# The last group of a two-layer graph network: bias rows on TensorE, low parts and edge selects moved, the order of the two last contexts changed

## The chip, the cores and the metric

The kernel runs on the eight NeuronCores of one Trainium2 chip. Each core works alone on 16 of the 128 graphs; nothing is exchanged between the cores. The metric is the device time of the slowest core in microseconds. The kernel before the change takes 353.58 us, the median of three runs (353.44 to 353.68).

The engines are TensorE (PE in the profile), VectorE (DVE), ScalarE (ACT), GpSimd (POOL) and SyncE (SP, which here only issues DMAs). TensorE writes its results to PSUM banks; GpSimd has no instruction here that reads a bank.

## The reference

`x` is 128 graphs of 128 nodes with 384 features, `adj` an adjacency of 0 and 1. Two layers run one after the other on `h = relu(layernorm(x))`; each adds its output to `x`. The change touches the end of the second layer:

```python
u = jnp.einsum('bld,bmd->blm', h, h) / jnp.sqrt(d)
p = jax.nn.softmax(u, axis=-1)
delta = p * adjacency
attn = delta / (jnp.sum(delta, axis=2, keepdims=True) + 1e-10)
h_left = jnp.einsum('bld,ed->ble', h, W_left) + b_left
h_self = jnp.einsum('bld,ed->ble', h, W_self) + b_self
h_right = jnp.einsum('bld,ed->ble', h, W_right) + b_right
attn_left = jnp.where(j > i, attn, 0.0)
attn_right = jnp.where(j < i, attn, 0.0)
diag_a = jnp.diagonal(attn, axis1=1, axis2=2)
ctx = (jnp.einsum('blm,bmd->bld', attn_left, h_left) + diag_a[..., None] * h_self
       + jnp.einsum('blm,bmd->bld', attn_right, h_right))
mu = jnp.mean(ctx, axis=-1, keepdims=True)
var = jnp.mean(jnp.square(ctx - mu), axis=-1, keepdims=True)
x = x + jax.nn.relu((ctx - mu) / jnp.sqrt(var + 1e-12) * gamma + beta)
```

The first layer is of the same build, with two sub-layers (named A and B in the kernel) and learned scores.

## The kernel before

**Tiling.** A core handles its 16 graphs in four groups of four (`G = 4`). `l0_phase` runs the first layer for all groups, keeping TensorE fed by interleaving sub-layer A of one group with B of the group before; its order stands in the list `order`. `l1_phase` then runs the second layer, group by group. Each phase is a block: each engine has its own program, and the engines wait for one another by semaphores only. Nothing is scheduled at run time: the order on each engine is that of the code.

**Split products.** Matrix products are formed from a high part (a cast to fp32r) and a low part (value minus high part), as three matmuls hi*hi, hi*lo, lo*hi (`split_product`, lines 1224 to 1226 in the second layer). So each value that goes into a product needs a cast (ScalarE) and a subtraction.

**The last group before the change.** TensorE forms, graph by graph, the values LEFT, RIGHT and SELF (nine matmuls of 384 columns each) into a ring of four PSUM banks (`pq`), and the context of a graph (six matmuls of 386 columns) one graph behind. `value_order` holds this order. VectorE adds the bias to each value on its way from the bank (`value_out`, line 1394); ScalarE casts the high part (`value_high`, line 1301); GpSimd forms the low part (`value_low`, line 1695). The attention weights: ScalarE takes exponentials (line 1331), VectorE multiplies by two masks (`masked`, lines 1434 and 1435), sums the diagonal (`diagonal`, line 1440) and forms the low parts (`context_low`, line 1448). When a context lands, VectorE adds the diagonal part (`context_out`, line 1403), takes mean and variance (`last_variance`, lines 1529 to 1542), centres and multiplies by gamma (`last_centre`, line 1546); GpSimd raises to the power -1/2 (`last_inverse`, line 1730); VectorE scales and adds beta (`last_end`, line 1561). Relu and the residual run on ScalarE and GpSimd for graphs 0 and 1 (lines 1366 and 1743), and on VectorE in one instruction for graphs 2 and 3 (`last_residual`, line 1567). Each finished graph is stored by a DMA of its own; the very last is issued by ScalarE (line 1372).

In the same stretch the group before is being finished: GpSimd multiplies by gamma and adds beta (`before_affine`, lines 1736 and 1738), VectorE adds the residual (lines 1454 and 1553).

**The end of the first layer.** At its end TensorE forms six products `pt` of 512 columns (`project`) through a ring of three PSUM banks (`pp`). Each is cast by ScalarE (`pt_high`, line 458) and read again by VectorE (`pt_low`, line 636), which frees the bank; between them both engines split the weights of the second layer (`weights_high`, line 510, and `weights_low`, line 681).

## Time and profile before

| | before |
|---|---|
| time, median of three runs | 353.58 us |
| time of the profiled execution | 354.24 us |
| span of its slowest core (core 1) | 352.5 us |
| spans of the eight cores | 350.8 to 352.5 us |
| granted TensorE clock, mean per core | 0.982 to 0.990 |
| busy share PE / DVE / ACT / POOL | 93% / 76% / 48% / 61% |

The span is the time from the first to the last instruction on the slowest core; the time of the same execution is 1.7 us longer. Instructions are named in the trace by engine, line, operation and tile (`l_pq` is the second layer's bank ring), with the idle time before them and what ended it in brackets. The busy share is an average over the span: in most of it TensorE is the busy engine, in the last 30 us others are.

### The profile page before, as it was taken

Reading aid. Unit: us, or ns where it says so; the run is one execution under the profiler, and the core shown is the slowest. Engines: PE = TensorE matmul, PEld = TensorE weight load, DVE = VectorE, ACT = ScalarE, POOL = GpSimd, SP = SyncE. Lnnn points to the kernel's source line nnn. Section 1 sums busy time; section 2 is a strip of 40 time slices with the busy share of each in tenths; the row PEclk is TensorE's granted clock in tenths of the full one; section 3 lists DMA queues with packets and bytes.
Section 4 is the critical chain, followed back from the end, with each engine's and each line's share of the span. In section 5 each row is a group of like instructions: output and inputs, shape, how many; then the busy total and the mean of one; then the engine's idle time right before and its main releaser. Section 6 shows DMA issues by size and latency. Waiting matters only on the chain. (4 is left out here: it accounts for less than half of the span.)

```text
span 352.5 us, 5271 instructions; the slowest of 8 cores (350.8 to 352.5 us)
## 1 busy us (share of the span) xinstructions
PE 329.4 (93%) x1893; PEld 303.9 (86%) x1893; DVE 267.5 (76%) x572; ACT 169.2 (48%) x329; POOL 214.4 (61%) x252
## 2 busy tenths in 40 slices
PE   6998999999999999999999999889999999998860
PEld 6787989989989989989988989889989999997860
DVE  3765776737565768856878876938999889999997
ACT  1545462635438334538461785475506705716120
POOL 3132653511740893824876534549958998998984
PEclk9999999999999999999999999999999999999995
DMA  7895280020470000067100462031264000250213
GB/s 160 228 202 142 67 231 3 1 60 3 125 136 2 1 0 2 2 174 221 60 1 0 136 166 75 0 119 32 89 164 137 3 28 1 92 178 0 91 67 113
DMA packets 26570, 29.19 MB, mean 83 GB/s; under 512 B 1328, under 2 KB 26288, under 8 KB 26544
## 3 DMA queue, kind: packets, MB, share of 16 engines
q1 hardware_dynamic: 26400, 28.65, 29.4%
q8 instruction: 15, 0.25, 0.3%
q10 hardware_dynamic: 144, 0.20, 0.2%
q14 instruction: 11, 0.09, 0.1%
HBM read 23.34 MB, written 5.51 MB: 82 GB/s over the span
## 5 line engine op out<-in xcount | busy, mean ns | idle before, releaser
L636 DVE TENSOR_TENSOR pt_lo<-pp,pt_hi 128x512 fp32r<-128x512 f32 x48 | 32.6, 685 | 29.7 <-ACT pt_hi L458 29.5
L907 POOL TENSOR_TENSOR val_lo<-val,val_hi 128x384 fp32r<-128x384 f32 x31 | 30.2, 980 | 38.1 <-ACT val_hi L465 37.5
L458 ACT CAST pt_hi<-pp 128x512 fp32r<-128x512 f32 x48 | 28.1, 586 | 52.4 <-PE pp L354 52.4
L1224 PE MATMUL l_pq<-kept_w_hi,ht_split 128*128 128x384 f32 x144 | 49.3, 342 | 0.8 <-DVE l_val L1394 0.6
L1225 PE MATMUL l_pq<-kept_w_lo,ht_split 128*128 128x384 f32 x144 | 48.4, 336 | 0.0
L1226 PE MATMUL l_pq<-kept_w_hi,ht_split 128*128 128x384 f32 x144 | 48.4, 336 | 0.0
L1695 POOL TENSOR_TENSOR l_val_lo<-l_val,l_val_hi 128x384 fp32r<-128x384 f32 x32 | 32.6, 1042 | 2.6 <-ACT l_val_hi L1301 2.6
L880 POOL TENSOR_TENSOR m_right<-adj_n,after 128x512 f32<-128x512 f32 x8 | 10.5, 1312 | 37.5 <-DMA adj_n<-in_adj 37.5
L465 ACT CAST val_hi<-val 128x384 fp32r<-128x384 f32 x32 | 16.1, 514 | 31.9 <-DVE val L649 31.6
L1224 PEld LDWEIGHTS l_pq<-kept_w_hi,ht_split 128*128 128x128 f32 x144 | 27.1, 188 | 2.1 <-DVE l_val L1394 2.1
L1225 PEld LDWEIGHTS l_pq<-kept_w_lo,ht_split 128*128 128x128 f32 x144 | 27.1, 188 | 0.0
L1226 PEld LDWEIGHTS l_pq<-kept_w_hi,ht_split 128*128 128x128 f32 x144 | 27.1, 188 | 0.0
L915 POOL TENSOR_TENSOR eu<-um 128x512 f32<-128x512 f32 x7 | 10.0, 1432 | 27.1 <-DVE um L661 27.1
L649 DVE TENSOR_TENSOR val<-pq,bias 128x384 f32<-128x384 f32 x32 | 17.0, 551 | 7.3 <-PE pq L354 7.3
L352 PE MATMUL pp<-ht_hi_a,kept_w_hi 128*128 128x512 f32 x54 | 21.3, 394 | 0.0
L354 PE MATMUL pp<-ht_hi_a,kept_w_lo 128*128 128x512 f32 x54 | 21.3, 394 | 0.0
L353 PE MATMUL pp<-ht_lo_a,kept_w_hi 128*128 128x512 f32 x54 | 21.3, 394 | 0.0
L353 PE MATMUL pp<-ht_split,w_hi 128*128 128x512 f32 x54 | 21.1, 390 | 0.0
L354 PE MATMUL pp<-ht_split,w_lo 128*128 128x512 f32 x54 | 21.1, 390 | 0.0
L352 PE MATMUL pp<-ht_split,w_hi 128*128 128x512 f32 x54 | 21.0, 389 | 0.0
L1301 ACT CAST l_val_hi<-l_val 128x384 fp32r<-128x384 f32 x32 | 14.8, 509 | 12.9 <-DVE l_val L1394 12.9
L1394 DVE TENSOR_TENSOR l_val<-l_pq,l_bias 128x384 f32<-128x384 f32 x32 | 16.3, 544 | 2.9 <-PE l_pq L1226 2.9
(232 smaller groups left out, 1054.8 us busy)
## 6 DMA issues: line engine op xcount, KB each, us to landing
xres<-in_x SPq DMA_DIRECT2D x4, 768.0 KB, 7.3
xin<-x_scratch SPq DMA_DIRECT2D x4, 768.0 KB, 6.9
xin<-in_x SPq DMA_DIRECT2D x3, 768.0 KB, 9.1
x_scratch<-xres SPq DMA_DIRECT2D x3, 768.0 KB, 3.6
adj_tr<-in_adj_t SPq DMA_DIRECT2D x8, 256.0 KB, 6.2
adj_n<-in_adj SPq DMA_DIRECT2D x8, 256.0 KB, 7.3
l_xres<-x_scratch SPq DMA_DIRECT2D x2, 768.0 KB, 7.0
out<-l_xres SPq DMA_DIRECT2D x2, 768.0 KB, 4.3
```

Source lines behind the costliest of these rows:

```text
L352: pe.matmul(out, l_hi, r_hi, start=(n == 0), stop=False)
L353: pe.matmul(out, l_hi, r_lo, start=False, stop=False)
L354: mm = pe.matmul(out, l_lo, r_hi, start=False, stop=(n == last))
L458: act.copy(pt_hi[:, m, w, :], bank[:]).then_inc(pt_hi_ready[s], 1)
L636: dve.tensor_tensor(pt_lo[:, m, w, :], bank[:], pt_hi[:, m, w, :].bitcast(F32), ALU.subtract).then_inc(empty, 1)
L649: dve.tensor_tensor(val[:, i, :], bank[:, 0:H], bias[:, s, :], ALU.add).then_inc(empty, 1)
L907: pool.tensor_tensor(val_lo[:, i, 0:H], val[:, i, :], val_hi[:, i, 0:H].bitcast(F32), ALU.subtract).then_inc(val_lo_ready[s], 1)
L1224: pe.matmul(out_ap, l_hi, r_hi, start=(n == 0), stop=False)
L1225: pe.matmul(out_ap, l_hi, r_lo, start=False, stop=False)
L1226: mm = pe.matmul(out_ap, l_lo, r_hi, start=False, stop=(n == last))
L1394: dve.tensor_tensor(out_buf[:, i, 0:H], bank[:, 0:H], bias[:, w, :], ALU.add).then_inc(empty, 1)
L1695: pool.tensor_tensor(val_lo[w][:, i, 0:H], val[w][:, i, :], val_hi[w][:, i, 0:H].bitcast(F32), ALU.subtract).then_inc(val_lo_ready, 1)
```

## The change

It does four things in the last group of the second layer, and needs a preparation in the first.

1. **Bias.** A value's bias is added by one more matmul at its start: `ones` (128x128 of ones) times `bias_rows` (row 0 the high parts of the biases, row 32 the low parts, zeros elsewhere). The banks then hold finished values. ScalarE casts the high part straight from the bank and copies SELF out of it; VectorE forms the low part straight from the bank (`last_low`) in place of GpSimd.
2. **Edges.** In halves of two graphs: VectorE multiplies the exponentials by the unmasked adjacency once (`edges`), ScalarE casts, VectorE forms the low part, and GpSimd picks the upper and lower triangle of both parts and the diagonal by `affine_select` (ten selects of 256 elements). ScalarE sums the diagonal. The two masks of the last group are no longer made by GpSimd in the group before.
3. **Variance.** Three small operations per graph (the softmax sum, its square, times epsilon, plus the variance) go from VectorE to GpSimd, in front of the power: five dependent instructions of 128x1 in place of one.
4. **Order.** VectorE takes both last contexts out of their banks before it centres either; relu and residual of graph 2 go to ScalarE and GpSimd.

The preparation: two more `memset`s at the start, two casts of one row of 1152 elements on ScalarE and one subtraction of such a row on VectorE ahead of the six last `pt` tiles of the first layer. Two semaphores of the weight loads are saved: the weights 3 to 5 of the first layer now share one, and each waits until all three have landed.

```diff
         def loaded_of(n):
 
 
-            return (w_loaded[n - 1], 16) if n < 6 else (w_loaded[n - 4], 32)
+            if n < KC:
+                return w_loaded[n - 1], 16
+            if n < 2 * KC:
+                return w_loaded[2], 16 * KC
+            return w_loaded[n - 2 * KC], 32 if n < 2 * KC + 2 else 16 * (KC + 1)
...
+
+                    act.wait_ge(l1_consts_loaded, 16 * (len(l1_consts) + 1))
+                    act.wait_ge(rows_step, 1)
+                    for row in (slice(0, 1), slice(LOW_ROW, LOW_ROW + 1)):
+                        high = act.copy(kept["bias_rows"][row], kept["l1_consts"][0][row])
+                    high.then_inc(rows_high, 1)
...
             dve.memset(val_lo[:, :, H:HV].bitcast(F32), 0.0).then_inc(consts_set, 1)
+            dve.memset(kept["ones"][:].bitcast(F32), 1.0)
+            dve.memset(kept["bias_rows"][:].bitcast(F32), 0.0).then_inc(rows_step, 1)
...
                     residual(t - 2)
+            def bias_rows():
+                low = slice(LOW_ROW, LOW_ROW + 1)
+
+                dve.wait_ge(rows_high, 1)
+                dve.tensor_tensor(kept["bias_rows"][low], kept["l1_consts"][0][low], kept["bias_rows"][low].bitcast(F32), ALU.subtract)
+
...
-            def values(w, i, table):
+            def values(t, w, i, table):
                 bank, full = open_bank(("val", w, i), table)
                 cut = slice(i * S, (i + 1) * S)
+                if t == groups - 1:
+                    pe.matmul(bank[:, 0:H], kept["ones"][:], kept["bias_rows"][:, w, :], start=True, stop=False)
                 split_product(bank[:, 0:H], [
                     ((ht_hi[:, k, cut], ht_lo[:, k, cut]), (w_hi[w][:, k, :], w_lo[w][:, k, :]))
-                    for k in range(KC)]).then_inc(full, 1)
+                    for k in range(KC)], t < groups - 1).then_inc(full, 1)
 
             def context(t, i, table):
 
-                pe.wait_ge(et_lo_ready, t + 1)
-                pe.wait_ge(val_lo_ready, val_step(t, RIGHT, i))
+                if t < groups - 1:
+                    pe.wait_ge(et_lo_ready, t + 1)
+                    pe.wait_ge(val_lo_ready, val_step(t, RIGHT, i))
+                else:
+                    pe.wait_ge(sides_ready, i // 2 + 1)
+                    for w in (LEFT, RIGHT):
+                        _, _, lowered, use = bank_of(("val", w, i), table)
+                        pe.wait_ge(lowered, use)
                 bank, full = open_bank(("ctx", i), table)
                 split_product(bank[:, 0:HV], [
                     ((et_hi[:, w, i, :], et_lo[:, w, i, :]), (val_hi[w][:, i, :], val_lo[w][:, i, :]))
...
+            def last_iteration(t):
+                table = jobs(t)
+
...
+                def last_high(w, i):
+                    bank, full, _, use = bank_of(("val", w, i), table)
+
+                    act.wait_ge(full, use)
+                    act.copy(val_hi[w][:, i, 0:H], bank[:, 0:H]).then_inc(val_hi_ready, 1)
+
+                def own_out(i):
+                    bank, full, empty, use = bank_of(("val", SELF, i), table)
+
+                    act.wait_ge(full, use)
+                    act.copy(own[:, i, 0:H], bank[:, 0:H]).then_inc(empty, 1)
+
+                def edges_high(part):
+
+                    act.wait_ge(et_masked, t + part + 1)
+                    act.copy(ea_hi[:, HALF[part]], ea[:, HALF[part]]).then_inc(et_hi_ready, 1)
+
+                def diagonals(part):
+
+                    act.wait_ge(diag_picked, part + 1)
+                    for i in range(HALF[part].start, HALF[part].stop):
+                        summed = act.activation(e_diag[:, i, :], e_diag[:, i, :], ACT.Copy, accum_out=diag[:, i:i + 1])
+                    summed.then_inc(diag_ready, 1)
+
...
+                crosses(table)
+                last_high(LEFT, 0)
+                exponentials(0)
+                last_high(RIGHT, 0)
+                exponentials(1)
+                own_out(0)
+                edges_high(0)
+                last_high(LEFT, 1)
+                edges_high(1)
+                last_high(RIGHT, 1)
+
+                act.wait_ge(out_ready, t - 2)
+                before_centre(0)
+                diagonals(0)
+                own_out(1)
+                diagonals(1)
+                before_centre(1)
+                last_high(LEFT, 2)
+                last_high(RIGHT, 2)
+                before_centre(2)
+                own_out(2)
+                last_relu_of(0)
+                last_high(LEFT, 3)
+                before_centre(3)
+                last_high(RIGHT, 3)
+                own_out(3)
+                last_relu_of(1)
+                before_relu()
+                last_relu_of(2)
...
+                def last_low(w, i):
+                    bank, _, empty, _ = bank_of(("val", w, i), table)
+
+                    dve.wait_ge(val_hi_ready, val_step(t, w, i))
+                    dve.tensor_tensor(val_lo[w][:, i, 0:H], bank[:, 0:H], val_hi[w][:, i, 0:H].bitcast(F32),
+                                      ALU.subtract).then_inc(empty, 1)
+
+                def edges(part):
+
+                    dve.wait_ge(e_ready, t + part + 1)
+                    dve.tensor_tensor(ea[:, HALF[part]], e[:, HALF[part]], adj_tr[:, HALF[part]], ALU.mult).then_inc(et_masked, 1)
+
+                def edges_low(part):
+
+                    dve.wait_ge(et_hi_ready, t + part + 1)
+                    dve.tensor_tensor(ea_lo[:, HALF[part]], ea[:, HALF[part]], ea_hi[:, HALF[part]].bitcast(F32),
+                                      ALU.subtract).then_inc(et_lo_ready, 1)
...
             def last_inverse(i):
-
+                table, at = jobs(groups - 1), slice(i, i + 1)
+                _, _, landed, use = bank_of(("ctx", i), table)
+
+                pool.wait_ge(last_q, 1)
+                pool.wait_ge(landed, use)
+                pool.tensor_tensor(q[:, 0, at], q[:, 0, at], c[(groups - 1) % 2][:, i, H:H + 1], ALU.add).then_inc(last_eps, 1)
+                pool.wait_ge(last_eps, 3 * i + 1)
+                pool.tensor_tensor(q[:, 1, at], q[:, 0, at], q[:, 0, at], ALU.mult).then_inc(last_eps, 1)
+                pool.wait_ge(last_eps, 3 * i + 2)
+                pool.tensor_tensor(q[:, 1, at], q[:, 1, at], num[:, N_L1_EPS, 0:1], ALU.mult).then_inc(last_eps, 1)
+                pool.wait_ge(last_eps, 3 * i + 3)
+                pool.wait_ge(last_mv, i + 1)
+                pool.tensor_tensor(q[:, 2, at], q[:, 1, at], mv[END][:, i, 1:2], ALU.add).then_inc(last_var, 1)
                 pool.wait_ge(last_var, i + 1)
-                pool.tensor_tensor(inv[END][:, 3, i:i + 1], q[:, 2, i:i + 1], num[:, RSQRT, 0:1], ALU.pow).then_inc(last_inv, 1)
+                pool.tensor_tensor(inv[END][:, 3, at], q[:, 2, at], num[:, RSQRT, 0:1], ALU.pow).then_inc(last_inv, 1)
...
+            def pick(dst, src, compare, sign):
+                return pool.affine_select(out=dst, in_=src, compare_op=compare, fill=0.0, base=0,
+                                          pattern=[[0, G // 2], [-sign, S]], channel_multiplier=sign)
+
+            def pick_sides(t, part):
+                cut = HALF[part]
+
+                pool.wait_ge(et_hi_ready, t + part + 1)
+                pick(et_hi[:, LEFT, cut], ea_hi[:, cut].bitcast(F32), ALU.is_gt, 1)
+                pick(et_hi[:, RIGHT, cut], ea_hi[:, cut].bitcast(F32), ALU.is_gt, -1)
+
+                pool.wait_ge(et_lo_ready, t + part + 1)
+                pick(et_lo[:, LEFT, cut], ea_lo[:, cut].bitcast(F32), ALU.is_gt, 1)
+                pick(et_lo[:, RIGHT, cut], ea_lo[:, cut].bitcast(F32), ALU.is_gt, -1).then_inc(sides_ready, 1)
+
+            def pick_diagonal(t, part):
+
+                pool.wait_ge(et_masked, t + part + 1)
+                pick(e_diag[:, HALF[part]], ea[:, HALF[part]], ALU.is_equal, 1).then_inc(diag_picked, 1)
```

The first of three places is the row preparation, on ScalarE at the end of the first layer. There it reads, before (`kept_w_hi` is the high part of the second layer's weights, `pt_hi` that of the six last tiles):

```order
L475 CAST eu_hi<-eu 128x512
L458 CAST pt_hi<-pp 128x512
L510 CAST kept_w_hi<-ht 128x1152
L458 CAST pt_hi<-pp 128x512
L510 CAST kept_w_hi<-c 128x1152
L458 CAST pt_hi<-pp 128x512
```

and after:

```order
L481 CAST eu_hi<-eu 128x512
L583 CAST bias_rows<-l_bias 1x1152 x2
L464 CAST pt_hi<-pp 128x512
L516 CAST kept_w_hi<-ht 128x1152
L464 CAST pt_hi<-pp 128x512
L516 CAST kept_w_hi<-c 128x1152
L464 CAST pt_hi<-pp 128x512
```

Two casts of a row stand in front of the six `pt` tiles; VectorE has its row subtraction, which waits for them, in front of its six subtractions.

The second place is the end of VectorE's program in the last group. Before, from the context of graph 2 on (`l1_c1` is the context, `l1_q` the column of the softmax sum and epsilon, `xres` holds `x` of the last group):

```order
L1403 SCALAR_TENSOR_TENSOR l1_c1<-l1_own,l1_diag,l1_pq2 128x385
L1529 SCALAR_TENSOR_TENSOR l1_q<-l1_z_sum,l1_c1 128x1
L1531 BN_STATS l1_stats1<-l1_c1 128x6
L1534 SCALAR_TENSOR_TENSOR l1_q<-l1_q,num 128x1
L1538 BN_AGGR l1_mv1<-l1_stats1 128x2
L1542 TENSOR_TENSOR l1_q<-l1_q,l1_mv1 128x1
L1546 SCALAR_TENSOR_TENSOR l1_c1<-l1_c1,l1_mv1,l1_gamma 128x384
L1403 SCALAR_TENSOR_TENSOR l1_c1<-l1_own,l1_diag,l1_pq3 128x385
```

and the same stretch to the end, after:

```order
L1509 SCALAR_TENSOR_TENSOR l1_c1<-l1_own,l1_diag,l1_pq2 128x385
L1634 BN_STATS l1_stats1<-l1_c1 128x6
L1637 BN_AGGR l1_mv1<-l1_stats1 128x2
L1509 SCALAR_TENSOR_TENSOR l1_c1<-l1_own,l1_diag,l1_pq3 128x385
L1634 BN_STATS l1_stats1<-l1_c1 128x6
L1637 BN_AGGR l1_mv1<-l1_stats1 128x2
L1642 SCALAR_TENSOR_TENSOR l1_c1<-l1_c1,l1_mv1,l1_gamma 128x384 x2
L1657 SCALAR_TENSOR_TENSOR l1_c1<-l1_c1,l1_inv1,l1_beta 128x384 x2
L1663 SCALAR_TENSOR_TENSOR xres<-l1_c1,xres 128x384
```

The three operations on `l1_q` are gone from VectorE, centring comes after both contexts, and one residual of two is left.

The third place is the end of GpSimd's program. Before (`l1_zc0` is the group before, `l1_inv1` the power, `xin` holds its `x`):

```order
L1695 TENSOR_TENSOR l1_val_lo1<-l1_val1,l1_val_hi1 128x384
L1736 TENSOR_TENSOR l1_zc0<-l1_zc0,l1_gamma 128x384
L1738 TENSOR_TENSOR l1_zc0<-l1_zc0,l1_beta 128x384
L1743 TENSOR_TENSOR xres<-xres,l1_c1 128x384
L1730 TENSOR_TENSOR l1_inv1<-l1_q,num 128x1
L1743 TENSOR_TENSOR xres<-xres,l1_c1 128x384
L1730 TENSOR_TENSOR l1_inv1<-l1_q,num 128x1
L1750 TENSOR_TENSOR xin<-xin,l1_zc0 128x384
```

and after, from the second relu-and-residual addition on:

```order
L1875 TENSOR_TENSOR xres<-xres,l1_c1 128x384
L1853 TENSOR_TENSOR l1_q<-l1_q,l1_c1 128x1
L1855 TENSOR_TENSOR l1_q<-l1_q 128x1
L1857 TENSOR_TENSOR l1_q<-l1_q,num 128x1
L1860 TENSOR_TENSOR l1_q<-l1_q,l1_mv1 128x1
L1862 TENSOR_TENSOR l1_inv1<-l1_q,num 128x1
L1882 TENSOR_TENSOR xin<-xin,l1_zc0 128x384
L1853 TENSOR_TENSOR l1_q<-l1_q,l1_c1 128x1
```

The eight low parts (line 1695) are gone from GpSimd; four more dependent operations stand in front of each power, and `xin` is added between the powers of graphs 2 and 3.

## Rows read from the trace of the kernel before

**Rows 1.** Busy time of each engine in two stretches; columns: stretch, length, engines, clock

```profile
320.00:325.00 5.00, 3.80 (x22) 3.48 (x21) 5.00 (x11) 3.54 (x6) 4.03 (x4) 1.00 0.00 0
340.00:345.00 5.00, 1.30 (x6) 1.00 (x6) 4.85 (x10) 1.49 (x3) 4.83 (x6) 0.85 0.04 15
```

**Rows 2.** TensorE in order of time: start, duration, engine, line, operation, idle before

```profile
325.34 0.44 PE L1224 MATMUL l_pq<-l_val_hi,l_et_hi 128*128 128x386 f32 x1 [1.53 <-DVE l_et_lo L1448]
...
340.71 0.41 PE L1224 MATMUL l_pq<-l_val_hi,l_et_hi 128*128 128x386 f32 x1 [1.10 <-issue]
...
341.49 0.34 PE L1225 MATMUL l_pq<-l_val_lo,l_et_hi 128*128 128x386 f32 x1
341.67 0.34 PE L1226 MATMUL l_pq<-l_val_hi,l_et_lo 128*128 128x386 f32 x1
```

**Rows 3.** VectorE and ScalarE's queue in order of time, the last instructions

```profile
349.59 0.56 DVE L1567 SCALAR_TENSOR_TENSOR xres<-l_c,xres 128x384 f32<-128x384 f32 x1
350.19 0.37 ACTq L1372 DMA_DIRECT2D out<-xres  x1
```

**Rows 4.** VectorE and GpSimd in order of time, at 301 and at 326 us

```profile
301.26 1.75 DVE L1454 SCALAR_TENSOR_TENSOR l_xres<-l_zc,l_xres 128x1536 f32<-128x1536 f32 x1
301.80 1.26 POOL L1641 TENSOR_TENSOR l_inv<-l_inv,l_mv 128x4 f32<-128x4 f32 x1
...
326.11 1.01 POOL L1736 TENSOR_TENSOR l_zc<-l_zc,l_gamma 128x384 f32<-128x384 f32 x1
326.14 2.60 DVE L1454 SCALAR_TENSOR_TENSOR l_xres<-l_zc,l_xres 128x1536 f32<-128x1536 f32 x1
...
327.20 2.41 POOL L1738 TENSOR_TENSOR l_zc<-l_zc,l_beta 128x384 f32<-128x384 f32 x1
```

**Rows 5.** VectorE's groups by form from 200 us on: count, busy us, mean ns

```profile
L1440 DVE SCALAR_TENSOR_TENSOR l_e_diag<-l_e,adj_diag,ident 128x128 f32<-128x128 f32 x16 | 10.0, 661 | 0.0
L1394 DVE TENSOR_TENSOR l_own<-l_pq,l_bias 128x384 f32<-128x384 f32 x16 | 8.6, 547 | 1.0 <-PE l_pq L1226 1.0
...
L1546 DVE SCALAR_TENSOR_TENSOR l_c<-l_c,l_mv,l_gamma 128x384 f32<-128x384 f32 x4 | 2.4, 607 | 0.0
L1542 DVE TENSOR_TENSOR l_q<-l_q,l_mv 128x1 f32<-128x1 f32 x4 | 2.3, 584 | 0.4
...
L1534 DVE SCALAR_TENSOR_TENSOR l_q<-l_q,num 128x1 f32<-128x1 f32 x4 | 1.5, 374 | 0.0
```

**Rows 6.** GpSimd's groups by form from 200 us on

```profile
L1142 POOL TENSOR_TENSOR l_zc<-l_zc,l_gamma 128x384 f32<-128x384 f32 x8 | 7.9, 1016 | 0.0
...
L1702 POOL TENSOR_SCALAR_AFFINE_SELECT l_m_lr<-l_adj_tr 128x512 f32<-128x512 f32 x8 | 5.2, 677 | 0.7 <-DMA l_adj_tr<-in_adj_t 0.7
...
L1730 POOL TENSOR_TENSOR l_inv<-l_q,num 128x1 f32<-128x1 f32 x4 | 2.9, 716 | 1.2 <-DVE l_q L1542 1.0
...
L1658 POOL TENSOR_TENSOR l_q<-l_q 128x4 f32<-128x4 f32 x3 | 0.6, 197 | 0.0
```

**Rows 7.** The end of the first layer, three engines in order of time

```profile
204.11 0.58 ACT L458 CAST pt_hi<-pp 128x512 fp32r<-128x512 f32 x1
204.59 1.16 ACT L510 CAST kept_w_hi<-ht 128x1152 fp32r<-128x1152 f32 x1
...
205.00 0.68 DVE L636 TENSOR_TENSOR pt_lo<-pp,pt_hi 128x512 fp32r<-128x512 f32 x1
205.78 1.36 DVE L681 TENSOR_TENSOR kept_w_lo<-ht,kept_w_hi 128x1152 fp32r<-128x1152 f32 x1
...
207.62 0.39 PE L352 MATMUL pp<-ht_hi_a,w_hi 128*128 128x512 f32 x1
```

**Rows 8.** The start of the first layer: the third of the three weights, and its readers

```profile
31.96 1.16 ACT L510 CAST w_hi<-ht 128x1152 fp32r<-128x1152 f32 x1
35.38 1.88 DVE L624 SCALAR_TENSOR_TENSOR ht_lo_a<-pp,ht_hi_a 128x512 fp32r<-128x512 f32 x3
39.24 0.40 PE L352 MATMUL pp<-ht_hi_a,kept_w_hi 128*128 128x512 f32 x1
```

191 lines of the change are left out of this document (101 added, 90 removed).

## The prediction, written before the result was known

> **What bounds the kernel now.** I read the page first (which engine is busy in which slice), then the table of stretches for the last 40 us, then the engines there in order of time, then the groups by form for prices, and last the end of the first layer, since the change also puts work there. Over the whole span TensorE is the busy engine. In the last group it is not: between 320 and 325 us it works 3.80 of 5.00 us while VectorE works 5.00, and between 340 and 345 VectorE works 4.85 and GpSimd 4.83 [rows 1]. TensorE waits 1.53 us at 325.34 for the low part of the attention weights and 1.10 us at 340.71, and its last matmul starts at 341.67 and ends at 342.0 [rows 2]. VectorE goes on to 349.59 + 0.56 = 350.15, then ScalarE issues the last store at 350.19 [rows 3]; the span ends at 352.5. So the last 8 us before the store belong to VectorE, and TensorE could be 2 or 3 us earlier without moving the end.
>
> VectorE's 100% is not all work. At 326.14 it starts an instruction on two SBUF tensors that takes 2.60 us; the same instruction took 1.75 at 301.26. GpSimd ran a multiplication from 326.11 to 327.12, and GpSimd's next addition, which costs 1.0, took 2.41 from 327.20: it ended 1 us after VectorE's 328.74. At 301.80 a GpSimd operation of four columns took 1.26 us and ended with VectorE's [rows 4]. So the two engines shut each other out, whole instruction against whole instruction, when VectorE reads two SBUF tensors; VectorE's operations with one operand in a bank show no such stretching: 16 of them average 547 ns [rows 5]. This decides the forecast: GpSimd's and VectorE's two-tensor work add up, whichever engine holds it.
>
> The Trainium skill states this as a lock ("SBUF — State Buffer", section "SBUF: two separate sides"): the pair of ports is held for the full instruction and the loser blocks. The rows above agree, both in direction and in length. Nothing in the sum needs the page.
>
> **The change part by part.** Everything is counted from the profiled execution: its last VectorE instruction ends at 350.15, its span is 352.5, its time 354.24, which is 0.66 above the median of 353.58; I carry the difference over to the median.
>
> *TensorE.* Twelve matmuls more. Two of the last ones start 0.18 apart [rows 2], so 12 x 0.18 = 2.1 us. The waits of the last group (1.53, 1.10, and about 1 us of smaller ones that I read as part of the same lateness) can go: last end 342.0 - 3.6 + 2.1 = 340.5 at the latest and 339.6 with every gap closed. That is at least 9 us before the present end, so TensorE's part costs and gives nothing by itself.
>
> *VectorE.* It loses four additions of SELF (4 x 0.55), the diagonals (4 x 0.66), the operations on `l_q` (4 of 0.58 and 4 of 0.37, mostly waiting for GpSimd: free ones of four columns cost 0.20 [rows 6]) and one residual [rows 5]. The low parts it takes on replace its own bias additions one for one, from the bank, at the same price. That is some 9 us off an engine that was full for 30. VectorE stops being the bound.
>
> *GpSimd.* It loses eight low parts (8 x about 1.0) and gains ten selects of 256, twelve operations of one column and one 384-column addition. What it then does from the first select to the last power: when can it start? Without its wait TensorE would have come to the first context at 325.34 - 1.53 = 323.8; three values of nine matmuls before that (3 x 1.57), plus three bias matmuls, SELF of graph 0 lands at 319.8; ScalarE copies it (0.5) before it may cast the edges (0.4): 320.7. Then ten selects: half of 0.68 plus the fixed 0.2 of the smallest operation [rows 6], less overlap, 0.37 each = 3.7. Four pairs of multiply and add at 2 x 1.02 = 8.2. Four inverses: four dependent operations of 0.20 and 0.08 between them, and a power, whose undisturbed ones I take as 0.56 of the mean of 0.72: 1.7 each = 6.7. Three additions of 0.95 = 2.85. Sum 21.5, so the last power ends at 342.2 if nothing ever shuts GpSimd out.
>
> It will be shut out. In this time VectorE has, on two SBUF tensors: four edge operations (0.3), one residual of 1536 (1.65), three of 384, four centrings and three scalings (0.5 each, [rows 5] less the 0.1 of overlap) = 7.9 us. GpSimd is busy all the time, so only what falls into a power (0.5 each, it reads at its start) or between two operations is free. I followed both queues in their order, giving the pair to whoever waited first: 5.2 us of the 7.9 land on GpSimd. Last power at 347.4. Then VectorE's last scaling and residual, 1.1, with GpSimd's addition for graph 2 (0.95) getting in between: 349.5. Against 350.15 this is **-0.6**. Ends: no collision at all, 342.2 + 1.1 = 343.3 (-6.8, but VectorE's own tail after 339.6 needs until about 344); every collision, +2.0. I take -0.6, by following the queues, and keep both ends. The masks of the last group also vanish from the group before (two of 0.68 [rows 6]); this moves GpSimd's next eight operations, which shut VectorE out at that group's end; worth 0 to -0.8, I take **-0.2**.
>
> *The bias rows.* Two casts of one row of 1152 stand in front of six `pt` tiles. The trace has no one-row cast; a cast of 1152 elements on 128 rows is 1.16 [rows 7]. If the price goes by the elements of a row, two cost 2.2, from 204.11 to 206.3; the row subtraction (1.36) follows to 207.7, and only then the first `pt_lo`, to 208.35. It frees the bank for the fourth tile, which TensorE starts at 207.62 today, while `pt_lo` started at 205.00: slack 207.62 - 205.68 = 1.9, delay 2.7 [rows 7]. TensorE waits **+0.8**, in a stretch where it is never idle, and everything behind shifts. Low end 0 (a row is cheap on one partition, as fixed cost alone: 0.2), high end 2.2 (the delay meets no slack further on). I take the proportional price, the nearest row.
>
> *At nothing.* The two memsets run while VectorE waits for `x`. The shared semaphore: the third weight landed just before its cast at 31.96; now all three casts wait for it, the third ends about 35.3, and the casts of `ht` behind it move by 1.3; their low parts ended at 37.2 and TensorE reads them at 39.24 [rows 8]. Covered, with 1.8 to spare; without that slack it costs up to 1.3.
>
> A rule that speaks against the change: "GPSIMD Engine Reference", section 4.1 (the Trainium skill), keeps elementwise work on VectorE because GpSimd is about twice slower. At four columns the trace says otherwise: 0.20 on GpSimd [rows 6], no more than VectorE's. The cost here is being shut out, not the speed.
>
> Sum: 0.8 - 0.6 - 0.2 = 0.0; 353.58 and a little below: **353.5 us**. No difference that a measurement of this kernel can tell, for which I take 0.2%, 0.7 us.
>
> **The rivals.** *R1, GpSimd is shut out half as often.* 2.6 us of 5.2: the two queues fall into step, VectorE's centrings inside the powers. The end is 2.6 earlier and the added addition may miss the scaling: -2.6 to -3.5, so 350.1 to 351.0. For it: VectorE is 9 us lighter, so it waits more and competes less. Against: GpSimd has no idle time in my count after 326 us, so every VectorE operation meets it.
>
> *R2, slower: the rows on ScalarE.* The same mechanism as my +0.8, but without slack further on: the casts and subtractions of tiles 2 to 6 are all 2.2 late, and TensorE pays it all, 2.2 - 0.8 = 1.4 more: 354.9. It decides from the point where the second bank is freed later than TensorE needs it, 0.3 us of slack in my count. For it: both engines alternate there with weight splits of 1.16 and 1.36. Against: ScalarE had waits of its own between the later tiles.
>
> *R3, TensorE's pace.* The tail falls in behind TensorE: 339.6 plus out of the bank, statistics, centring, scaling and residual of the last graph, about 4.5: 344.1; with +0.8, 348.3. Against it is GpSimd's sum alone, 342.2 for the last power without one collision.
>
> **How the numbers follow.** Forecast 0.41 (its own range 352.4 to 354.6: faster 0.06, same 0.30, slower 0.05), R1 0.28 and R3 0.05, both faster, R2 0.22, slower, and 0.04 for something that I don't see, in equal parts on the side of no change and of slower. Faster 0.39, same 0.32, slower 0.29. The range for 8 in 10: from R1's middle, 350.6, to a little above R2, 355.2.
>
> **What would show it.** Right: GpSimd nearly without idle from 321 to 347 with small operations of 128x1 well above 0.20 on average; VectorE waiting for GpSimd in front of its scalings; TensorE's last matmul near 341 (339.6 plus the shift); a wait of 0.8 on TensorE near 207.6 for `pt_lo`. Wrong: row casts of 0.2 or 0.3 and no wait there; a first context that TensorE has to wait for; a last power well ahead of 346.

## The result and the profile after

The kernel after the change takes 352.82 us (median of 10 runs), the one before 353.64 (10 runs on the same chip); the ratio is 0.9975, with a 95% interval of 0.9966 to 0.9985. That is 0.88 us faster (0.5 to 1.2): a difference clear of zero, and a little over the 0.2% that the prediction took as the least that can be told, though the interval reaches below that. The forecast was 353.5. The chip has a slower state, in which one of the ten runs of after took 385.76 us; this ratio and all those below are of runs in the fast state.

| | before | after |
|---|---|---|
| span of the slowest core | 352.5 us | 351.0 us |
| spans of the eight cores | 350.8 to 352.5 | 349.9 to 351.0 |
| start of the last group's scores, mean of the cores | 311.55 | 312.18 |
| scores to the end of the last residual | 37.75 | 35.92 |
| last residual's end to the end of the span | 2.35 to 2.50 | 2.31 to 2.41 |

The last group is the yardstick of all that follows: from its first scores matmul on TensorE to the end of VectorE's last residual. It is the same on all eight cores to 0.06 us, but for one or two cores of three experiments, while the start of the scores differs by 1 to 3 us from core to core and from profile to profile. Before, the scores start at 312.40 on the core whose rows stand ahead of the prediction, and [rows 3] end at 350.15: 37.75. TensorE of the kernel after, in order of time, at the start of the scores:

```profile
312.72 1.59 PE L1261 MATMUL l_pp<-ht_split 128*128 128x256 f32 x12
```

So the last group gave 1.83 us. The scores start 0.6 later on the mean, which fits the row preparation (0.8 below) within the scatter of the starts. 1.83 - 0.8 = 1.0 agrees with the 0.88 of the timing.

The two stretches of [rows 1], after (stretch, length, busy time of TensorE, its weight loads, VectorE, ScalarE, GpSimd, then clock and DMA), and the whole stretch between the first select and the last power:

```profile
320.00:325.00 5.00, 5.00 (x31) 5.00 (x30) 3.07 (x6) 3.02 (x9) 4.10 (x10) 1.00 0.02 3
340.00:345.00 5.00, 0.00 (x1) 0.00 (x0) 4.86 (x9) 0.82 (x2) 4.61 (x10) 0.86 0.54 197
321.00:347.00 26.00, 19.00 (x109) 18.68 (x107) 21.30 (x34) 10.31 (x26) 24.43 (x42) 0.93 0.21 76
```

TensorE is full from 320 to 325, where it waited 1.53 us [rows 2], and is done at 340.00; VectorE is down from 5.00 to 3.07 there; GpSimd works 24.43 of 26.00 us, and most of the rest are the steps of 0.08 between dependent operations. GpSimd is the bound of this stretch, as forecast.

The end of the last group after, VectorE, GpSimd, ScalarE and the stores in order of time:

```profile
343.29 0.99 POOL L1882 TENSOR_TENSOR xin<-xin,l_zc 128x384 f32<-128x384 f32 x1
...
343.60 1.63 DVE L1642 SCALAR_TENSOR_TENSOR l_c<-l_c,l_mv,l_gamma 128x384 f32<-128x384 f32 x2
344.24 0.51 POOL L1853 TENSOR_TENSOR l_q<-l_q,l_c 128x1 f32<-128x1 f32 x1
...
346.15 0.55 POOL L1862 TENSOR_TENSOR l_inv<-l_q,num 128x1 f32<-128x1 f32 x1
346.67 0.99 POOL L1875 TENSOR_TENSOR xres<-xres,l_c 128x384 f32<-128x384 f32 x1
346.74 1.34 DVE L1657 SCALAR_TENSOR_TENSOR l_c<-l_c,l_inv,l_beta 128x384 f32<-128x384 f32 x1 [0.98 <-POOL l_inv L1862]
347.69 0.33 SPq L1231 DMA_DIRECT2D out<-xres  x1
348.11 0.56 DVE L1663 SCALAR_TENSOR_TENSOR xres<-l_c,xres 128x384 f32<-128x384 f32 x1
348.70 0.37 ACTq L1478 DMA_DIRECT2D out<-xres  x1
```

VectorE waits 0.98 us for the last power (346.15). Then GpSimd's addition for graph 2 starts 0.07 earlier than VectorE's scaling, and the scaling takes 1.34 where free ones take 0.60. A one-column operation of GpSimd beside VectorE's centrings takes 0.51; free ones take 0.19.

The end of the first layer after, the rows that answer [rows 7]:

```profile
203.60 2.32 ACT L583 CAST bias_rows<-l_bias 1x1152 fp32r<-1x1152 f32 x2
...
205.95 1.35 DVE L857 TENSOR_TENSOR bias_rows<-l_bias,bias_rows 1x1152 fp32r<-1x1152 f32 x1 [1.38 <-ACT bias_rows L583]
207.32 0.69 DVE L648 TENSOR_TENSOR pt_lo<-pp,pt_hi 128x512 fp32r<-128x512 f32 x1
208.06 0.50 PE L358 MATMUL pp<-ht_hi_a,w_hi 128*128 128x512 f32 x1 [0.80 <-DVE pt_lo L648]
```

One row of 1152 costs ScalarE 1.16 us and VectorE 1.35, as much as 128 rows do. TensorE waits 0.78 to 0.80 on every core.

### The profile page after: what moved, and what is told of

Its sections match the earlier page's. It is cut to its first block and busy times, and to the rows that moved or that the text cites. A ratio compares the mean times of both kernels' runs of the same rounds, so it can differ in the third digit from the quotient of the medians.

```text
span 351.0 us, 5315 instructions; the slowest of 8 cores (349.9 to 351.0 us)
## 1 busy us (share of the span) xinstructions
PE 331.2 (94%) x1905; PEld 308.1 (88%) x1905; DVE 262.1 (75%) x552; ACT 174.9 (50%) x345; POOL 213.4 (61%) x269
## 5 line engine op out<-in xcount | busy, mean ns | idle before, releaser
L464 ACT CAST pt_hi<-pp 128x512 fp32r<-128x512 f32 x48 | 28.1, 587 | 50.5 <-PE pp L360 50.4
L1250 PEld LDWEIGHTS l_pq<-kept_w_lo,ht_split 128*128 128x128 f32 x144 | 27.2, 189 | 0.0
L1251 PEld LDWEIGHTS l_pq<-kept_w_hi,ht_split 128*128 128x128 f32 x144 | 27.2, 189 | 0.0
L1813 POOL TENSOR_TENSOR l_val_lo<-l_val,l_val_hi 128x384 fp32r<-128x384 f32 x24 | 23.7, 1016 | 1.1 <-ACT l_val_hi L1334 1.1
L359 PE MATMUL pp<-ht_split,w_hi 128*128 128x512 f32 x54 | 21.1, 390 | 0.0
L360 PE MATMUL pp<-ht_split,w_lo 128*128 128x512 f32 x54 | 21.1, 390 | 0.0
L510 ACT ACTIVATE c<-c,rsum 128x384 f32<-128x384 f32 x28 | 15.0, 614 | 3.6 <-DVE rsum L688 3.6
L613 DVE BATCH_NORM_STATS2 stats<-c 128x6 f32<-128x384 f32 x28 | 14.2, 554 | 2.7 <-ACT c L510 2.7
```

The source lines that it names most:

```text
L359: pe.matmul(out, l_hi, r_lo, start=False, stop=False)
L360: mm = pe.matmul(out, l_lo, r_hi, start=False, stop=(n == last))
L464: act.copy(pt_hi[:, m, w, :], bank[:]).then_inc(pt_hi_ready[s], 1)
L1250: pe.matmul(out_ap, l_hi, r_lo, start=False, stop=False)
L1251: mm = pe.matmul(out_ap, l_lo, r_hi, start=False, stop=(n == last))
L1813: pool.tensor_tensor(val_lo[w][:, i, 0:H], val[w][:, i, :], val_hi[w][:, i, 0:H].bitcast(F32), ALU.subtract).then_inc(val_lo_ready, 1)
```

## The experiments

Twelve kernels, all compared with the kernel before on the same chip. A ratio's distance from another is given in microseconds of 353.6. Many of these distances are within the intervals, or nearly; the two columns on the right, from the traces, are the firmer ones.

| kernel | median us | ratio to before, 95% | scores to last power | to last residual |
|---|---|---|---|---|
| after | 352.82 | 0.9975 [0.9966, 0.9985] | 33.95 | 35.92 |
| `rows_alone` | 354.73 | 1.0032 [1.0020, 1.0044] | 35.24 | 37.75 |
| `rows_early` | 352.11 | 0.9962 [0.9950, 0.9974] | 33.95 | 35.92 |
| `edges_first` | 352.20 | 0.9963 [0.9951, 0.9975] | 33.41 | 35.37 |
| `inverse_first` | 352.56 | 0.9973 [0.9964, 0.9982] | 32.90 | 35.54 |
| `no_bias_product` | 352.00 | 0.9953 [0.9937, 0.9969] | 33.27 | 35.24 |
| `no_residual` | 352.05 | 0.9950 [0.9936, 0.9964] | 32.87 | 34.85 |
| `variance_back` | 352.74 | 0.9971 [0.9959, 0.9982] | 33.05 | 34.84 |
| `centre_between` | 353.16 | 0.9979 [0.9970, 0.9987] | 34.06 | 36.02 |
| `residual_back` | 353.50 | 0.9992 [0.9983, 1.0000] | 34.27 | 35.52 |
| `three_edits` | 351.97 | 0.9950 [0.9938, 0.9963] | 33.73 | 34.98 |
| `four_edits` | 351.21 | 0.9928 [0.9914, 0.9941] | 32.62 | 34.98 |
| `store_later` | 351.32 | 0.9929 [0.9916, 0.9943] | 33.72 | 34.97 |

**The rows: one part alone, and out of the way.** `rows_alone` is the kernel before with the preparation only (the first four hunks of the diff of the change: shared semaphore, casts, memsets, subtraction); its last group is the old one. `rows_early` is the kernel after with the casts and their waits moved from behind `e_high` to ahead of it:

```diff
-                    e_high(B, t - 1)
-
                     act.wait_ge(l1_consts_loaded, 16 * (len(l1_consts) + 1))
                     act.wait_ge(rows_step, 1)
...
                     high.then_inc(rows_high, 1)
+                    e_high(B, t - 1)
```

> The kernel before with the preparation alone: the two memsets, the two row casts on ScalarE, the row subtraction on VectorE and the shared weight semaphore, with nothing of the last group changed. Theory (the change pays 0.8 us for its bias rows at the end of the first layer and gains more than that in the last group): +0.8 us against before, 354.4, all of it one wait of TensorE of 0.8 for the first low part of the six last tiles, and a last group of 37.7 us from its scores to its last residual, as before. Rival (the wait is made up for later, and the preparation is free): within 0.2 us of before.

> The changed kernel with the two row casts put in front of the cast of the last-but-one edges, where ScalarE has 2.8 us of waiting for GpSimd; the row subtraction stays. Theory: the wait of 0.8 on TensorE goes, the last group keeps its 35.9 us, so 0.8 less than the changed kernel: 352.0, or 1.6 less than before. Rival (the wait is made up for later): no difference to the changed kernel, 352.8.

`rows_alone` is 1.1 us slower than before (0.7 to 1.6), TensorE waits 0.77 to 0.81 at the place forecast, and its last group is 37.75 as before. In `rows_early` the casts run in a gap in which ScalarE waited 2.8 us for `eu`, the wait is gone on all cores, and the time falls by 0.5 (by the ratios) to 0.7 (by the medians), with intervals that overlap. ScalarE there, in order of time:

```profile
200.28 2.33 ACT L581 CAST bias_rows<-l_bias 1x1152 fp32r<-1x1152 f32 x2
203.18 0.62 ACT L481 CAST eu_hi<-eu 128x512 fp32r<-128x512 f32 x1 [0.57 <-POOL eu L940]
```

The wait of 0.8 us comes with the rows and goes with their place: the traces show it from both sides, and the timing agrees within its noise.

**Is TensorE the bound of the last group?** `no_bias_product` is the kernel after without the twelve bias matmuls:

```diff
-                if t == groups - 1:
-                    pe.matmul(bank[:, 0:H], kept["ones"][:], kept["bias_rows"][:, w, :], start=True, stop=False)
```

> The changed kernel without the twelve bias matmuls of the last group; the biases of that group's values are left out of the result. Theory (TensorE is ahead of the tail): TensorE's last matmul starts about 2.1 us earlier, and the end moves only by what the first edges gain, because ScalarE's copy of SELF of graph 0 lands three matmuls, 0.5 us, earlier: 352.3, 0.3 to 0.6 less than the changed kernel. Rival (the tail hangs on TensorE): 2.1 us less, 350.7.

TensorE ends 1.9 us earlier, the last residual 0.68. TensorE's pace is not the bound. What does arrive comes through GpSimd's queue, but not simply from its head: the first select is 0.55 earlier (three matmuls stand ahead of it), the first two powers are 0.54 earlier, the third only 0.17, and the last 0.68, since GpSimd's operations for graph 3 then meet less of VectorE's centring (two take 0.19 in place of 0.45).

**GpSimd's head.** `edges_first` lets ScalarE cast the edges of the first half before it copies SELF of graph 0, for which it waits.

```diff
-                own_out(0)
                 edges_high(0)
+                own_out(0)
```

> The changed kernel with ScalarE casting the first half of the edges before it copies SELF of graph 0 out of its bank. Theory (GpSimd's queue is the bound from its first select on, and that select waits for this cast, which stands behind SELF): the first select starts 1.3 us earlier, at about 6.9 us after the start of the scores in place of 8.2; GpSimd then waits for the second half of the edges, so that 0.5 to 1.2 us arrive at the end: 352.0, between 351.6 and 352.3. Rival (GpSimd's start is covered by a later wait, for the centred rows of the group before): no difference, 352.8.

GpSimd around the first select, after (first row) and, in the fence behind it, in this kernel:

```profile
320.90 1.20 POOL L1886 TENSOR_SCALAR_AFFINE_SELECT l_et_hi<-l_m_lr 128x256 fp32r<-128x256 f32 x2 [1.58 <-ACT l_m_lr L1417]
```

```profile
319.75 1.19 POOL L1886 TENSOR_SCALAR_AFFINE_SELECT l_et_hi<-l_m_lr 128x256 fp32r<-128x256 f32 x2 [0.39 <-ACT l_m_lr L1417]
```

The idle 1.58 us falls to 0.39, the select comes 1.18 earlier after the scores, 0.57 of it is left at the first power and 0.55 at the end. This row also decides the masks' term: GpSimd was idle in front of its first select, so what it was spared in the group before only lengthened that idle time. Nor did the last group start earlier for it: from the scores of the group before to its own it is 27.07 to 27.10 us on all cores, before and after.

**How much is GpSimd being shut out?** `no_residual` takes VectorE's 1536-column residual out of the last group:

```diff
-                residual(t - 2)
+                dve.wait_ge(shifted, t - 1)
+                dve.wait_ge(xres_loaded, 16 * (t - 1))
+                dve.memset(z_sum[:, (t - 1) % 2, 0:1], 0.0).then_inc(out_ready, 1)
```

> The changed kernel with VectorE's residual of 1536 elements in the last group replaced by a memset of one column; the residual of that group is left out of its result. It is 1.65 us on two SBUF tensors and shuts GpSimd out once. Theory (the two engines shut each other out, and GpSimd's queue is the bound): the last select of the diagonal takes 0.4 in place of 1.9 us and the whole GpSimd queue behind it comes 1.5 us earlier; the end 1.0 to 1.6 earlier, 351.5. Rival (GpSimd's time is its own and VectorE's instruction costs only VectorE): no difference, 352.8.

The last power comes 1.08 earlier, the first 1.7: part is lost between the second and the third, where GpSimd then waits for ScalarE's relu (1.05 us in front of an addition). So one VectorE instruction on two SBUF tensors, which takes 1.88 us in the kernel after, costs GpSimd about its length: 1.7 us at the first power and 1.9 at the second. The Trainium skill ("SBUF — State Buffer", section "SBUF: two separate sides") says that the pair of ports is held for the whole instruction and that whoever starts first has it. This agrees in both directions here: this instruction against GpSimd, and GpSimd's 0.99 against VectorE's scaling of 1.34.

**The order of GpSimd's tail.** `inverse_first` puts the last inverse ahead of GpSimd's addition to `xin`.

```diff
-                before_add()
                 last_inverse(3)
+                before_add()
                 last_add(2)
```

> The changed kernel with GpSimd's last power taken before its addition for the group before (order: power of graph 2, power of graph 3, that addition, addition for graph 2). Theory (the end of the last group is GpSimd's queue up to the last power, then VectorE's scaling and residual): the last power ends 1.0 us earlier, the scaling behind it meets that addition in place of the other, the end comes 0.8 to 1.0 earlier: 351.9. The stores of GpSimd's two additions then end as late as the last residual, so not more than that. Rival (the end is set by TensorE's or VectorE's own work): within 0.2 of the changed kernel, 352.8.

The power is 1.05 earlier, as it should be; the last residual only 0.38, and the time is that of the kernel after within its interval. Two additions now stand behind the power, and each of VectorE's last two instructions meets one (fence: VectorE and GpSimd, last instructions):

```profile
345.18 0.99 POOL L1882 TENSOR_TENSOR xin<-xin,l_zc 128x384 f32<-128x384 f32 x1
345.24 1.34 DVE L1657 SCALAR_TENSOR_TENSOR l_c<-l_c,l_inv,l_beta 128x384 f32<-128x384 f32 x1 [0.44 <-POOL l_inv L1862]
346.13 1.30 POOL L1875 TENSOR_TENSOR xres<-xres,l_c 128x384 f32<-128x384 f32 x1
...
346.62 1.23 DVE L1663 SCALAR_TENSOR_TENSOR xres<-l_c,xres 128x384 f32<-128x384 f32 x1
```

**Undoing the moves one by one.** `centre_between` (first diff) puts VectorE's centring of graph 2 back between the two last contexts. `variance_back` (second diff) returns the softmax sum, square, epsilon and variance to VectorE, as three operations per graph, in place of the four of 128x1 that GpSimd has ahead of each power:

```diff
                 last_stats(2)
+                last_centre(2)
                 context_out(t, 3, table)
                 last_stats(3)
-                last_centre(2)
                 last_centre(3)
```

```diff
+                    dve.scalar_tensor_tensor(q[:, 0, at], z_sum[:, t % 2, at], SUM_EPS, own_c[:, H:H + 1], ALU.mult, ALU.add)
+                    dve.scalar_tensor_tensor(q[:, 1, at], q[:, 0, at], q[:, 0, at], num[:, N_L1_EPS, 0:1], ALU.mult, ALU.mult)
+                    dve.tensor_tensor(q[:, 2, at], q[:, 1, at], mv[END][:, i, 1:2], ALU.add)
...
-                pool.tensor_tensor(q[:, 0, at], q[:, 0, at], c[(groups - 1) % 2][:, i, H:H + 1], ALU.add).then_inc(last_eps, 1)
...
```

> The changed kernel with the centring of graph 2 again in front of the last context on VectorE. Theory (the end is GpSimd's queue; VectorE waits 1 us for the last power): within 0.3 us of the changed kernel, 352.8. Rival (taking both last contexts first is part of the gain): 0.5 us and more slower, 353.3 or more.

> The changed kernel with the three small operations per graph back on VectorE as before the change; GpSimd has only the power. Theory (GpSimd's queue bounds the tail): GpSimd loses 4 x 4 x 0.27 = 4.3 us and 1.1 of being shut out, VectorE gets twelve operations of 0.15 back that wait up to 0.9 each for GpSimd. VectorE has about 8 us of waiting in the tail, so the end comes 1 to 2.5 us earlier than in the changed kernel: 351.2, between 350.3 and 351.8. Rival (the variance on GpSimd is what brings the gain): back to or above before, 353.6 or more.

The order of the last contexts is worth 0.1 us of the last group; nothing measurable. With the variance on VectorE the last power is 0.9 and the last residual 1.1 earlier (1.6 on two cores), yet the time is that of the kernel after. The expectation (351.2) missed because the end had moved: the span now ends 3.5 to 3.6 us behind the last residual, in place of 2.3 to 2.4. VectorE, GpSimd and the stores of this kernel, last instructions:

```profile
345.75 0.56 DVE L1674 SCALAR_TENSOR_TENSOR xres<-l_c,xres 128x384 f32<-128x384 f32 x1
345.82 1.34 POOL L1873 TENSOR_TENSOR xres<-xres,l_c 128x384 f32<-128x384 f32 x1 [1.28 <-ACT l_c L1429]
346.34 0.37 ACTq L1478 DMA_DIRECT2D out<-xres  x1
347.19 0.33 SPq L1231 DMA_DIRECT2D out<-xres  x1
```

GpSimd's addition for graph 2 is now the last thing: it waits 1.28 us for ScalarE's relu, and its store leaves 0.85 behind the other one. It leaves 35.7 after the scores, where the last store of the kernel after leaves at 35.95. The detour of graph 2 over ScalarE and GpSimd costs nearly all that the lighter GpSimd had won.

**Graph 2 back on VectorE.** `residual_back` is the kernel after, with relu and residual of graph 2 in one VectorE instruction again; ScalarE's relu and GpSimd's addition (last line) go, and SyncE stores graph 2 as soon as VectorE has finished it.

```diff
-            sp.wait_ge(last_ready, G)
+            sp.wait_ge(last_final, 1)
...
-                last_relu_of(2)
...
-            act.wait_ge(last_final, 1)
+            act.wait_ge(last_final, 2)
...
                 last_end(2)
+                last_residual(2)
                 last_end(3)
...
-                last_add(2)
```

> The kernel after the change, but the relu and the residual of graph 2 of the last group are one instruction on VectorE again (between the two last scalings), and ScalarE's relu and GpSimd's last addition are gone. Theory (what is left of the tail is the port pair that GpSimd's last addition holds): in the kernel after, VectorE waits 0.98 us for the last power and its last scaling then takes 1.34 in place of about 0.55, because GpSimd's addition of 0.99 began 0.07 earlier. The residual (0.56) fits into the wait, and the scaling is 0.75 shorter: from the start of the scores to the end of the last residual 35.1 to 35.2 in place of 35.92, time 352.0 to 352.1. Rival (the residual shuts GpSimd's one-column operations of graph 3 out and the last power comes later by what it takes): last power 34.4 to 34.5 in place of 33.95, last residual 35.5 to 35.7, time 352.4 to 352.6.

Neither case came. In the profile the last residual ends 0.40 earlier, as the rival said (the last power comes later, at 34.27 against its 34.4 to 34.5), but the time is longer than after's by 0.6 us (0.9992 against 0.9975, with intervals that just touch). What is late is the very last store. The DMA view of core 7 from 344 us on, after and then `residual_back`: bandwidth in 40 slices, and the last two stores with their time from issue to landing:

```profile
GB/s 369 96 0 198 396 260 21 0 0 0 0 0 0 0 0 0 0 0 205 375 273 21 14 307 375 178 0 0 36 0 0 0 0 0 0 0 0 0 0 0
...
out<-xres SPq DMA_DIRECT2D x1, 192.0 KB, 1.9
out<-xres ACTq DMA_DIRECT2D x1, 192.0 KB, 1.9
```

```profile
GB/s 369 376 355 96 0 218 382 253 21 0 0 0 0 0 157 382 294 41 0 0 0 0 0 239 362 205 50 0 20 14 20 0 0 0 0 0 0 0 0 0
...
out<-xres SPq DMA_DIRECT2D x1, 192.0 KB, 1.9
out<-xres ACTq DMA_DIRECT2D x1, 192.0 KB, 3.1
```

The store of the same 192 KB takes 3.1 us in place of 1.9 here, and 2.4 to 3.1 on the eight cores; its bulk is written at the old speed, and a small rest (the 20, 14 and 20 at its end) trickles in behind. In the kernels before and after it takes 1.9 to 2.0 us on every core.

The same views, cut at 350.3 us, tell what the rest waited for. They give each queue with its packets, MB and share of the 16 DMA engines' time. Queue 10 carries the last store: 128 packets of 1.5 KB and 16 of 4 bytes. Queue 14 has a packet of 8 KB of the kind that the trace calls instruction. `residual_back`, 349 to 350.3 us and, behind the dots, 350.3 to the end:

```profile
GB/s 0 0 0 0 0 47 47 189 378 189 378 284 378 378 331 378 331 378 331 378 331 378 236 95 48 95 95 0 0 0 252 0 0 0 0 0 0 0 0 0
q10 hardware_dynamic: 135, 0.18, 38.8%
q14 instruction: 1, 0.01, 1.5%
...
q10 hardware_dynamic: 9, 0.01, 2.8%
```

After, 349 to 350.3 us and 350.3 to 351:

```profile
q10 hardware_dynamic: 144, 0.20, 41.4%
...
q14 instruction: 1, 0.01, 5.4%
```

In `residual_back` the instruction packet is recorded from 350.00 to 350.31 us, and 8 packets of the store, one sixteenth of them, start one after another from 350.31 on. In the kernel after it comes at 350.40, when all packets of the store are through. It is so on all eight cores of `residual_back`: the 8 late packets start to 0.01 us when the instruction packet ends. So a sixteenth of the store, what one of 16 DMA engines would carry, stands behind an instruction packet.

**Combinations.** `three_edits` joins `rows_early`, `edges_first` and `residual_back`; `four_edits` adds `variance_back`.

> The kernel after the change with three edits together: the two row casts earlier on ScalarE, the edges of the first half cast ahead of SELF of graph 0, and the residual of graph 2 on VectorE. Theory (the three touch different waits, so their gains add up): 0.8 from the wait of TensorE at 207.6, 0.55 from the earlier selects, 0.75 from the last scaling; 352.8 - 2.1 = 350.7, last residual 34.6 after the start of the scores. Rival (the earlier selects are absorbed in GpSimd's waits between the powers once the tail is shorter): 351.2 to 351.4, last residual 35.1 to 35.3.

> As the kernel with three edits, and the operations of one column in front of the powers (softmax sum, square, epsilon, variance) are VectorE's again, as before the change. Theory (they cost GpSimd a chain of four dependent steps per graph, and with the residual on VectorE no addition of GpSimd is left behind the last power to eat the gain): last power about 0.9 earlier, last residual 0.5 to 0.9 earlier than with three edits, 33.8 to 34.1 after the start of the scores, time 349.9 to 350.3. Rival (VectorE is the bound again as soon as it holds residual and variance both): the last residual within 0.2 of the kernel with three edits or later, time 350.6 to 351.2.

`three_edits`: the last residual at 34.98 lies between the two cases, and the last store again takes 2.2 to 3.1 us, so 351.97. On six cores (2.7 to 3.1 us) 8 packets of the store again start when the instruction packet ends; on the other two (2.2 and 2.3 us) the instruction packet comes behind the store's last 1.5 KB packet and holds none of them. `four_edits`: the last power is 1.1 earlier, the last residual not at all; VectorE works without a gap behind the last contexts and is the bound again, as the rival said of the length. The time is nevertheless 0.8 better, as the store lands in 1.9 to 2.0 again (one of the eight cores has its last residual at 34.41, the others at 34.98).

What sets these two groups of kernels apart is the store of graph 2, which SyncE issues: in `residual_back` and `three_edits` it leaves 1.93 us ahead of the last one and has just landed when that is issued; in all others the two leave within 0.4 to 1.2 us and overlap by 0.7 us or more, and the last one lands after 1.9 to 2.2. `store_later` was made to test this: `three_edits`, and the store of graph 2 held back until the last power.

```diff
             sp.wait_ge(last_final, 1)
+            sp.wait_ge(last_inv, G)
             sp.dma_start(out[n_graphs - 2], tail_x[:, G - 2, :]).then_inc(last_stored, 16)
```

> The kernel with three edits, with one wait more: SyncE issues the store of graph 2 only when the last power is done (33.8 after the start of the scores in place of 33.1), so that it still runs when ScalarE issues the very last store, 1.2 us later, as it did in the kernels before and after the change. In the two kernels with the residual of graph 2 on VectorE and the variance on GpSimd, the last store takes 2.2 to 3.1 us from issue to landing in place of 1.9 on every core, with the store ahead of it just ended. Theory A (a store issued as the one ahead of it ends is the slow one): the last store lands after 1.9 to 2.1 again, the span ends 37.4 after the scores on every core, time 351.1 to 351.3. Theory B (the delay belongs to something else at that moment, an instruction load or the program's own timing): landing stays at 2.2 to 3.1, the span at 37.6 to 38.5, time 351.9 to 352.1.

The DMA view of the same core and window:

```profile
GB/s 0 0 0 0 0 0 0 7 273 369 219 43 0 109 382 335 48 0 0 0 0 0 0 0 0 0 0 0 0 0 0 0 0 0 0 0 0 0 0 0
...
out<-xres SPq DMA_DIRECT2D x1, 192.0 KB, 2.0
out<-xres ACTq DMA_DIRECT2D x1, 192.0 KB, 1.9
```

The compute engines do the same in the same time (last residual 34.97), the last store lands after 1.9 to 2.1 us, the tail behind it is gone, and the kernel is 0.7 us faster than `three_edits` (0.9929 against 0.9950, with intervals that just touch) for one wait more.

Those are theory A's numbers, but they do not show theory A, for the wait moved two things. It moved the earlier store by 0.73 us, and it moved the instruction packet out of the last store: the packet now starts 0.44 to 0.69 us ahead of the store's first packet. On this core, queue 14 from 346.4 to 346.9 us, with the last store's packets from 347 on:

```profile
q14 instruction: 1, 0.01, 5.0%
...
q10 hardware_dynamic: 144, 0.20, 53.6%
```

On the one core where it ends 0.2 us inside the store, the store takes 2.1 us. So the traces speak for what the expectation named as theory B, an instruction load. They also say why the distance between the stores mattered. In the thirteen other kernels, before and after among them, the packet starts 2.9 to 3.7 us behind SyncE's issue of its last store. If ScalarE issues its store 1.93 us behind SyncE, that is in the middle of its packets on most cores; if the two issues are 0.4 to 1.2 us apart, it is 0.25 us or more after their end, in every trace. In `store_later` the packet starts 1.4 to 1.6 us behind SyncE's issue; why one wait more brings it forward stays open. Whether a store just landed costs the next one anything by itself is not shown: the two cores of `three_edits` with no packet held leave 0.2 to 0.4 us for it at most.

`four_edits` and `store_later` are both faster than either kernel of the change: 0.7% under before, 0.46% under after.

## Why the prediction came out as it did

The forecast of 353.5 lies 0.7 above the result, inside its range. The 0.88 is a little over the 0.7 that was taken as no difference: the side that was given 0.39 came. By its steps:

- **What bounds the last group.** Right. VectorE stops being the bound (it waits 1.53 us and 0.98 us for GpSimd's powers), GpSimd takes over, and TensorE, free of waits, ends 27.28 us after the scores; forecast 27.2 to 28.1. `no_bias_product` shows that its end does not matter.
- **The bias rows, +0.8.** Right in place, cause and size: 0.80 on TensorE for `pt_lo`, 1.1 (0.7 to 1.6) in `rows_alone`, taken back by `rows_early`. R2, 2.2 in full, did not come.
- **The last group, -0.6.** The mechanism was right, the term was mis-sized: it measured -1.83. The first select came 8.17 after the scores (forecast 8.3), GpSimd's own work, at the durations of undisturbed operations, was about 21.1 (21.5), so that about 4.7 (5.2) of the 25.8 us from the first select to the last power is time shut out, and the tail behind the last power 1.97 (2.1): 0.13 + 0.4 + 0.5 + 0.13 = 1.2. Four small errors had the same sign, and the term was the small difference between 37.75 us measured and 37.1 added up. The two larger pieces are prices of GpSimd's own work (0.4) and the following of the two queues, which put 5.2 us of VectorE's two-tensor work on GpSimd (0.5). GpSimd's one-column operations in front of the powers average 0.26 us, less than the "well above 0.20" that was forecast.
- **The masks, -0.2.** Wrong. The step took GpSimd's relief in the group before as time at the end; but GpSimd waits 1.58 us for ScalarE's cast in front of its first select, and nothing of it arrives. It was luck that this wrong -0.2 made up for a sixth of the 1.2 us that the term above was short.
- **At nothing.** The memsets and the shared weight semaphore: no wait for either shows in after, where the three casts start at 29.18, 30.24 and 31.29, without a gap. In that profile the weights were there earlier than I had read from [rows 8], so the slack that I relied on was not tried. That slack was also misread: [rows 8] leave 39.24 - 37.26 = 1.98 us, of which a shift of 1.3 would have left 0.7, not 1.8. `rows_alone` holds the shared semaphore too; it costs 1.1 us (0.7 to 1.6), of which 0.8 is the wait for `pt_lo`.
- **R1**, shut out half as often, did not happen (4.7 of 5.2 us). Its time, 350.1 to 351.0, was not reached; a part of the gain that it named came, from smaller terms.
- **R3**, TensorE's pace, did not come: the last residual ends 8.6 us behind TensorE's last matmul, where R3 had 4.5, and 1.9 us less on TensorE moved it by 0.68.
- **What the prediction did not see.** That two of the moves hold the last residual back: with the variance back on VectorE it comes 1.1 us earlier, and with graph 2's residual back 0.4, though neither alone made the kernel faster. Since neither of them nor the order gives anything, the 1.83 us must come from what is left, the low parts straight from the bank, SELF's additions and the edges by selects. That is by exclusion; none of these was undone alone.

## What to carry to other kernels

When the bound engine hands work to a neighbour, write down that engine's queue with its waits, head and tail: here the gain was set by when GpSimd could start (1.58 us idle, of which swapping two ScalarE instructions brought 0.55 to the end) and by which of its instructions held the port pair behind the last power. Price a one-row operation by its columns and look for a gap of its engine to put it in. And follow the end down to the landing of the last store, with all that uses the DMA engines at that moment: the path to it became 0.4 us shorter in `residual_back`, an instruction packet then fell into it, and the kernel was 0.6 us slower.

## What the hardware showed that was not expected

- An instruction packet of 8 KB (recorded with 0.3 to 0.8 us) that falls among the packets of a 192 KB store holds one sixteenth of it back: the store takes 2.4 to 3.1 us to land, on all 14 cores where that happened, in place of 1.9 to 2.3 on the others. One wait more on SyncE, which moved the packet out of the store, went with 0.7 us less.
- A power of one column takes GpSimd 0.55 us, a product of one column 0.19, with 0.08 between dependent ones: five such steps in a row are 1.6 us in front of a result that VectorE waits for, against three operations on VectorE (`variance_back`), of which two take 0.16 to 0.20 and the third, which meets GpSimd, 0.16 to 1.01.
- Two engines in step: beside VectorE's pair of centrings (1.63 us for two, 1.14 in `variance_back`, where GpSimd has only a power) GpSimd's one-column operations take 0.45 to 0.51, so that even the smallest operation waits for a whole neighbour.
